# Attention in two chunks with a carried state, row normalising on ACT in both layers, and a new order of work in the first stage and around the change of layers

## The chip, the cores and the metric

The kernel runs on one core of a Trainium2 chip. The metric is the device time of one execution in microseconds (us), lower is better. The engines are called PE (TensorE, matrix products), ACT (ScalarE, activations), DVE (VectorE), POOL (GpSimd) and SP (SyncE, which issues most DMAs).

## The reference

Eight sequences of 512 tokens with 128 features pass two layers. Each layer normalises its rows, computes a sequence branch `s` and a mixture-of-experts branch `g`, and adds the product of both to `x`:

```python
xn = _layernorm(x)
s = _L0_attn_ref(xn, ...)            # h[t] = a[t] * h[t-1] + sigmoid(g[t]) * tanh(v[t]), a scan over 512 tokens
g = _silu(_L0_ffn_ref(xn, ...))      # 8 experts in 4 groups, best group, F = 256
x = x + s * g
xn = _layernorm(x)
s = _L1_attn_ref(xn, ...)            # linear attention, features elu(x) + 1, causal
g = _silu(_L1_ffn_ref(xn, ...))      # 8 experts, top 2, hidden 128, and one shared expert
x = x + s * g
```

The linear attention of the reference goes in chunks of C tokens and carries a sum of keys and of key-value products from one to the next (the denominator is the same with ones for the values):

```python
A = where(mask, einsum('bcd,bsd->bcs', qi, ki), 0)
num = einsum('bcs,bse->bce', A, vi) + einsum('bcd,bde->bce', qi, kv_sum)
kv_sum = kv_sum + einsum('bcd,bce->bde', ki, vi)
```

## The kernel before

Each engine has its own instruction stream, written out by hand, and the streams meet through counted semaphores: `.then_inc(s["c_xn"], 1)` raises one, `eng.wait_ge(s["c_xn"], k + 1)` holds the engine, and with it everything behind that line in its stream, until the count is reached. The names `wait(eng, name, value)` are the same wait, left out for values that are zero or less. P is 128, TPS = 4 row tiles make up a sequence, SEQS = 8.

*First stage.* For each sequence q, DVE takes the mean and variance (`stats`), POOL makes `rstd` and `nmr` (minus mean times rstd), and the rows are normalised: ACT does six sequences (`normalise`, L475, four Identity activations), DVE two (`normalise`, L1167, sequences 1 and 2, listed in `ON_DVE`). PE turns the rows (`turn_xn`, L700), ACT copies them out (`xnT_out`), PE routes (`route`), ACT takes the routers' tanh. DVE finds each token's group and its place in the sorted order (`groups`, `usable`, `counts`, `slots`), and POOL scatters rows with indirect DMAs. The recurrence of a sequence is `rec_project` on PE, `rec_tanh` on ACT, `rec_value` and `rec_scan` on DVE, `rec_turn` on PE, `rec_out` on ACT.

*Expert stage of layer 0.* PE, ACT and DVE each run `late_slot(n)` for 35 sorted row tiles (SORTED). Extra work is hung on numbered slots: at `T_GY` = (21, 27) ACT takes the Silu of the rows that POOL gathered back for sequences 0 and 1, and from `T_TURN` = 25 on layer 1 is prepared for sequence 0 (turned, values, query, key, scores of the router).

*Layer 1.* The loop `for j in range(SEQS)` with `for u in range(SLOTS)` inside (18 slots) runs on PE, ACT, DVE and POOL. Slot u holds on PE one `gate_up(j, u)` (L878, three matmuls of 512 columns) and, for odd u, one `unit_down` (L892). DVE scales each slot's result (`scaled`, L1357; `shared_hidden`, L1351, for the shared expert), ACT takes the Silu (`unit_silu`, L610), POOL multiplies (`hidden1`, L421). Three buffers and three PSUM banks rotate (RING), so a late DVE holds PE's next `gate_up`. Hung on the slots are: the attention of sequence j (`scores` L861, `masked` L1327, `attend` L865, all four row tiles against all earlier ones), the router's rest for sequence j + 1 (`softmax_exp`, `ranks` L1279, `scored` L1289), and the preparation of the sequence after it: gathered rows (`gated`, `added`), `stats1`, `variances` on DVE, `normalised` on POOL (L400), `turn_xn1`, `values`, `query`, `key` on PE, and their copies and `relu` on ACT. `feature_exp` and `query_or_key` (POOL, L416) make the features. PE, ACT and DVE switch j together; which instruction comes first on an engine is the order in which the loop body lists them. For the first sequence (j = 0) other slots hold, as sequence 1 is prepared there at the start.

## Time and profile before

| | us |
|---|---|
| runs | 432.27 (median of 3; 431.64 to 440.02) |
| profiled execution | 433.57 |
| its span | 431.5 |
| busy in the span: PE | 393.0 (91%) |
| DVE | 285.0 (66%) |
| POOL | 239.5 (56%) |
| ACT | 210.3 (49%) |
| first stage, from 0 to 62.2 | 62.2 |
| expert stage of layer 0, to 182.7 | 120.5 |
| change of layers and j = 0, to 219.9 | 37.2 |
| j = 1 to j = 7 and the end | 211.6 |

Times in the rows below are us from the span's start unless marked ns. PE is the matmul part of TensorE and PEld its weight loads, which overlap. A row of a timeline gives start, length, engine, line, operation, the tiles it writes and reads, how many like it follow in one piece, and in brackets the idle time ahead of it with what ended that. A row of the windows gives the stretch, its length, the busy time of PE, PEld, DVE, ACT and POOL with the number of instructions, then the granted clock of PE as a share of full speed, the busy share of the DMA engines and GB/s. A row of the lines gives the count, the busy time in us and the mean of one in ns, and then the idle time ahead of them. The chain goes back from the last instruction through what released each.

### The profile page before, as it was taken

Reading aid. Unit: us, or ns where it says so; the run is one execution under the profiler, and the core shown is the slowest. Engines: PE = TensorE matmul, PEld = TensorE weight load, DVE = VectorE, ACT = ScalarE, POOL = GpSimd, SP = SyncE. Lnnn points to the kernel's source line nnn. Section 1 sums busy time; section 2 is a strip of 40 time slices with the busy share of each in tenths; the row PEclk is TensorE's granted clock in tenths of the full one; section 3 lists DMA queues with packets and bytes.
Section 4 is the critical chain, followed back from the end, with each engine's and each line's share of the span. In section 5 each row is a group of like instructions: output and inputs, shape, how many; then the busy total and the mean of one; then the engine's idle time right before and its main releaser. Section 6 shows DMA issues by size and latency. Waiting matters only on the chain.

```text
span 431.5 us, 6122 instructions
## 1 busy us (share of the span) xinstructions
PE 393.0 (91%) x1837; PEld 283.1 (66%) x1837; DVE 285.0 (66%) x736; ACT 210.3 (49%) x399; POOL 239.5 (56%) x235
## 2 busy tenths in 40 slices
PE   8979779999996989788899999999999999999995
PEld 6664347988885978654667557556656656676672
DVE  6978944333333455239589699599598697776553
ACT  3766764455543576475183372462462552642211
POOL 4547784700042530334958958958949949475352
PEclk9869886999996999989999999999999999999999
DMA  8994312500041000260330240330510600603200
GB/s 230 249 399 163 93 49 64 137 0 2 2 124 24 2 24 2 100 213 0 106 118 0 62 185 0 91 156 0 188 58 0 236 11 1 222 0 130 92 26 24
DMA packets 26591, 38.64 MB, mean 90 GB/s; under 512 B 2496, under 2 KB 22848, under 8 KB 24128
## 3 DMA queue, kind: packets, MB, share of 16 engines
q1 hardware_dynamic: 24512, 34.03, 24.1%
q0 software_dynamic: 2048, 4.23, 3.2%
q8 instruction: 16, 0.26, 0.3%
q14 instruction: 15, 0.12, 0.1%
HBM read 29.20 MB, written 9.05 MB: 89 GB/s over the span
## 4 chain that ended last, share of the span: by engine, by line
PE 59%; DVE 11%; issue 10%; ACT 8%; POOL 8%; another core or an unknown queue 2%; DMA 1%; POOLq 0%; DVEq 0%; ACTq 0%
PE ps L899 8%; PE ps L809 7%; PE ps L888 5%; PE ps L890 5%; PE ps L889 5%; PE ps L791 4%; POOL xn L406 4%; DVE ahead L1282 4%; PE ps L792 4%; PE ps L793 3%; PE ps L819 3%; PE ps L730 3%; DVE gu L1367 2%; PE ps L846 2%; PE ps L862 2%
## 5 line engine op out<-in xcount | busy, mean ns | idle before, releaser
L424 POOL TENSOR_TENSOR gu<-gu 128x512 f32<-128x512 f32 x64 | 83.3, 1307 | 61.6 <-DVE gu L1367 61.4
L617 ACT ACTIVATE gu<-gu 128x512 f32<-128x512 f32 x64 | 40.4, 631 | 114.4 <-DVE gu L1367 114.1
L888 PE MATMUL ps<-xc_round,w_round 128*128 128x512 f32 x144 | 87.7, 609 | 4.4 <-DVE gu L1355 4.0
L899 PE MATMUL ps<-gu,w2s 128*128 128x512 f32 x144 | 74.1, 597 | 2.5 <-POOL gu L424 2.5
L1367 DVE TENSOR_TENSOR gu<-ps,w_raw 128x512 f32<-128x512 f32 x64 | 44.0, 687 | 21.9 <-PE ps L890 20.4
L890 PE MATMUL ps<-xc_round,w_rest 128*128 128x512 f32 x144 | 57.0, 396 | 0.0
L889 PE MATMUL ps<-xc_rest,w_round 128*128 128x512 f32 x144 | 56.8, 394 | 0.0
L389 POOL DMA_INDIRECT xnT<-sorted_y,slot x32 | 31.4, 983 | 44.8 <-DMA sorted_y<-sorted_sb 36.9
L1223 DVE TENSOR_TENSOR sx_rest<-ps,sx_round 128x128 fp32r<-128x128 f32 x35 | 10.2, 292 | 65.8 <-ACT sx_round L549 64.0
L558 ACT COPY h0T<-ps 128x512 f32<-128x512 f32 x35 | 20.5, 587 | 50.8 <-PE ps L819 43.4
L888 PEld LDWEIGHTS ps<-xc_round,w_round 128*128 128x128 f32 x144 | 27.4, 190 | 26.7 <-issue 15.0
L809 PEld LDWEIGHTS ps<-w0d,h0T 128*128 128x128 f32 x280 | 37.4, 196 | 10.0 <-issue 7.2
L809 PE MATMUL ps<-w0d,h0T 128*128 x280 | 38.1, 280 | 6.3 <-ACT sorted_sb L562 6.3
L379 POOL DMA_INDIRECT sorted_rows<-sorted_sb,slot x32 | 34.7, 1083 | 15.6 <-issue 9.1
L791 PE MATMUL ps<-w_round,sx_round 128*128 x70 | 36.2, 518 | 5.0 <-DVE sx_rest L1223 4.2
L889 PEld LDWEIGHTS ps<-xc_rest,w_round 128*128 128x128 f32 x144 | 27.5, 191 | 16.7 <-issue 15.1
L899 PEld LDWEIGHTS ps<-gu,w2s 128*128 128x128 f32 x144 | 26.5, 188 | 11.7 <-POOL gu L424 5.7
L1367 DVE TENSOR_TENSOR gu<-ps,w0d 128x512 f32<-128x512 f32 x32 | 22.0, 689 | 16.2 <-PE ps L890 16.2
L1233 DVE SCALAR_TENSOR_TENSOR h<-sg,sorted_sb,ps 128x256 f32<-128x256 f32 x70 | 30.2, 473 | 2.4 <-ACT sg L554 1.8
L890 PEld LDWEIGHTS ps<-xc_round,w_rest 128*128 128x128 f32 x144 | 27.2, 189 | 6.3
L792 PE MATMUL ps<-w_round,sx_rest 128*128 x70 | 29.3, 418 | 0.0
L793 PE MATMUL ps<-w_rest,sx_round 128*128 x70 | 29.0, 414 | 0.0
(185 smaller groups left out, 783.3 us busy)
## 6 DMA issues: line engine op xcount, KB each, us to landing
w_raw<-score_rows SPq DMA_DIRECT2D x8, 1024.0 KB
sorted_sb<-score_rows SPq DMA_DIRECT2D x4, 1024.0 KB
w0d<-score_rows SPq DMA_DIRECT2D x4, 1024.0 KB
sorted_rows<-zero_rows SPq DMA_DIRECT2D x1, 2340.0 KB, 16.2
xa<-in_x SPq DMA_DIRECT2D x8, 256.0 KB, 4.6
w_raw<-in_gate_up SPq DMA_DIRECT2D x1, 2048.0 KB, 13.3
out_x<-xa SPq DMA_DIRECT2D x7, 256.0 KB
sorted_sb<-sorted_rows SPq DMA_DIRECT2D x1, 1690.0 KB, 8.7
```

Source lines behind the costliest of these rows:

```text
L379: pool.indirect_dma_start(sorted_rows, bass.IndirectOffsetOnAxis(ap=slot[:, t:t + 1], axis=0), rows[:, t, :], None).then_inc(scattered[h], 16)
L424: pool.tensor_tensor(gu[:, e % RING, 1, :], gu[:, e % RING, 0, :], gu[:, e % RING, 1, :], ALU.mult).then_inc(s["m_h"], 1)
L617: nc.scalar.activation(gu[:, e % RING, 0, :], gu[:, e % RING, 0, :], ACT.Silu).then_inc(s["m_sg"], 1)
L791: pe.matmul(bank, sx_round[:, par, :], w0_round[:, c], start=True, stop=False)
L792: pe.matmul(bank, sx_rest[:, par, :], w0_round[:, c], start=False, stop=False)
L793: return pe.matmul(bank, sx_round[:, par, :], w0_rest[:, c], start=False, stop=True)
L809: last = pe.matmul(ps[:, 6, 0:P], h0T[:, par, c * P:(c + 1) * P], w0d[:, bass.ds(g + c * P, P)], start=(c == 0), stop=(c == HC - 1))
L888: pe.matmul(bank, w13_round[:, c], xc_round[par][:, :], start=True, stop=False)
L889: pe.matmul(bank, w13_round[:, c], xc_rest[par][:, :], start=False, stop=False)
L890: pe.matmul(bank, w13_rest[:, c], xc_round[par][:, :], start=False, stop=True).then_inc(s["m_gu"], 1)
L899: pe.matmul(ps[:, 3, :], w2s[:, w * P:(w + 1) * P], gu[:, e % RING, 1, :], start=(e == 0), stop=(e == E1)).then_inc(s["m_y"], 1)
L1367: nc.vector.tensor_tensor(gu[:, e % RING, part, :], ps[:, BANKS[u % RING], :], spread[j % 2][(e - 1) // (E1 // 2)][:, c:c + SEQ], ALU.mult ...
```

## The change

- The attention goes in two chunks of two row tiles (CHUNK = 2). `scores` and `masked` stay inside a chunk; the second chunk takes the first one's part from a state: PE turns the first two tiles of keys (`turn_keys`), ACT copies them (`keys_out`), PE multiplies them with the values (`sum_state`), ACT copies the state of 128x129 (`state_out`), and `attend` takes two products with it in place of four with earlier tiles. They are hung on slots 2 to 6 (6 to 9 in j = 0).
- ACT normalises all sequences in the first stage. In layer 1 POOL makes only `rstd1` and `nmr1` (`scales`), and ACT applies them (`normalised`, at slot 11, for sequence 0 at slot T_TURN − 1 = 26 of the expert stage and for sequence 1 at slot 34).
- Around the change of layers `T_GY` is (23, 27) and `T_TURN` 27, `feature_exp(0)` stands in slot 1 of j = 0, and PE issues the first two `gate_up` (AHEAD) before the last two `down` of the expert stage.
- In the first stage DVE takes all `stats` first and `groups(1)` before `rec_value(0)`, and the orders of ACT and PE are changed.
- In layer 1 `ranks` moves from slot 0 to 1, behind `masked` and `shared_hidden`; `turn_xn1`, `values`, `query`, `key` and their copies move one slot back; on POOL `query_or_key` for keys stands behind `hidden1(j, 1)` and for queries behind `hidden1(j, 4)`, with waits for the keys' transposes and for `attend`.

The diff, cut to its core:

```diff
...
 NR = GROUPS + GROUPS * EPG
-T_GY = (21, 27)
-T_TURN = 25
+T_GY = (23, 27)
+T_TURN = 27
...
 PLACE_BANKS = (3, 7)
-ON_DVE = (1, 2)
...
 BANKS = (0, 1, 7)
-SCORE_BANKS = (6, 4, 4, 6)
-SCORES_AT = (0, 2, 4, 4)
-MASKED_AT = (1, 3, 5, 6)
-FIRST_SCORES_AT = (5, 6, 7, 8)
-FIRST_MASKED_AT = (6, 7, 8, 9)
+CHUNK = TPS // 2
+SCORE_BANKS = (6, 6, 4, 4)
+SCORES_AT = (0, 0, 2, 2)
+MASKED_AT = (1, 1, 3, 3)
+FIRST_SCORES_AT = (5, 5, 6, 6)
+FIRST_MASKED_AT = (6, 6, 7, 7)
+KEYS_AT, STATE_AT = 3, 6
+FIRST_KEYS_AT, FIRST_STATE_AT = 7, 9
 RING = 3
+AHEAD = 2
...
-            def normalised(k):
+            def scales(k):
                 pool.wait_ge(s["c_var"], k + 1)
+                wait(pool, "c_xn", k)
                 pool.tensor_tensor(rstd1[:, :], var1[:, :], minus_half[:, 0:TPS], ALU.pow).then_inc(s["c_rstd"], 1)
-                pool.wait_ge(s["c_rstd"], k + 1)
-                wait(pool, "c_turned", k)
-                for t in range(TPS):
-                    last = pool.tensor_scalar(xn1[:, t, :], xa[:, TPS * k + t, :], mv1[:, t, 0:1], rstd1[:, t:t + 1],
-                                              ALU.subtract, ALU.mult)
-                last.then_inc(s["c_xn"], 1)
+                pool.wait_ge(s["c_rstd"], 2 * k + 1)
+                pool.tensor_tensor(nmr1[:, :], nmr1[:, :], rstd1[:, :], ALU.mult).then_inc(s["c_rstd"], 1)
...
                 wait(pool, "c_a", TPS * k)
+                wait(pool, ("c_num", "c_keys")[i], k)
...
             gather(1)
-            normalised(0)
+            scales(0)
...
             gather(2)
-            normalised(1)
+            scales(1)
...
                 hidden1(j, 1)
-                if j + 1 < SEQS:
-                    query_or_key(j + 1, 0)
+                if 0 < j < SEQS - 1:
+                    query_or_key(j + 1, 1)
                 hidden1(j, 2)
-                if j + 1 < SEQS:
-                    query_or_key(j + 1, 1)
...
                 if j + 2 < SEQS:
-                    normalised(j + 2)
+                    scales(j + 2)
+                if j == 0:
+                    query_or_key(1, 1)
                 hidden1(j, 4)
+                if 0 < j < SEQS - 1:
+                    query_or_key(j + 1, 0)
...
                     gather(PSEQ[0] + j, slice(0, 2))
+                if j == 0:
+                    query_or_key(1, 0)
...
             normalise(0)
+            normalise(1)
             xnT_out(0)
+            normalise(2)
...
             xnT_out(2)
+            normalise(3)
             router_tanh(0)
-            normalise(3)
...
             normalise(7)
-            act.wait_ge(s["bias0_ready"], 1)
-            rec_tanh(0)
...
             router_tanh(1)
+            act.wait_ge(s["bias0_ready"], 1)
+            rec_tanh(0)
             act.wait_ge(s["experts0_in"], 16)
+            rec_tanh(1)
             round_w0(0)
-            rec_tanh(1)
...
+            def normalised(k):
+                act.wait_ge(s["c_rstd"], 2 * (k + 1))
+                wait(act, "c_turned", k)
+                for t in range(TPS):
+                    last = nc.scalar.activation(xn1[:, t, :], xa[:, TPS * k + t, :], ACT.Identity, bias=nmr1[:, t:t + 1],
+                                                scale=rstd1[:, t:t + 1])
+                last.then_inc(s["c_xn"], 1)
...
                 nc.scalar.copy(scoreT[:, :], ps[0:TPS * E1, bank, 0:P]).then_inc(s["c_scoreT_out"], 1)
+            def keys_out(j):
+                act.wait_ge(s["c_keys"], j + 1)
+                wait(act, "c_state", j)
+                nc.scalar.copy(key_rows[:, :, :], ps[:, 5, 0:CHUNK * P].rearrange("p (t d) -> p t d", d=P)).then_inc(s["c_keys_out"], 1)
+            def state_out(j):
+                act.wait_ge(s["c_state"], j + 1)
+                wait(act, "c_num", j)
+                nc.scalar.copy(state[:, :], ps[:, 5, 0:P + 1]).then_inc(s["c_state_out"], 1)
...
                     relu(0, 0, 5)
-                if n == T_TURN + 6:
+                if n == T_TURN + 5:
                     relu(0, 1, 5)
+                if n == T_TURN + 7:
+                    scoreT_out(0, 5)
+                    normalised(1)
...
             result_late(SORTED - 1)
-            feature_exp(0)
...
                         unit_silu(j, 0)
+                    if u == 11 and k + 1 < SEQS:
+                        normalised(k + 1)
...
                         unit_silu(j, u // 2)
+                    if u == (KEYS_AT if j > 0 else FIRST_KEYS_AT):
+                        keys_out(j)
+                    if u == (STATE_AT if j > 0 else FIRST_STATE_AT):
+                        state_out(j)
...
                         round_of(k)
+                    if u == 1 and j == 0:
+                        feature_exp(0)
...
                             gy_silu(k + 1)
-                        if u == 13:
+                        if u == 14:
                             xn1T_out(k + 1, 6)
-                        if u == 15:
+                        if u == 16:
                             relu(k + 1, 0, 6)
-                        if u == 16:
+                        if u == 17:
...
             def scores(j, sr):
-                pe.matmul(ps[:, SCORE_BANKS[sr], 0:SEQ - sr * P], kT[:, sr * P:(sr + 1) * P], qT[:, sr * P:SEQ],
+                stop = (sr // CHUNK + 1) * CHUNK * P
+                o = sr % CHUNK * CHUNK * P
+                pe.matmul(ps[:, SCORE_BANKS[sr], o:o + stop - sr * P], kT[:, sr * P:(sr + 1) * P], qT[:, sr * P:stop],
                           start=True, stop=True).then_inc(s["c_a"], 1)
+            def turn_keys(j):
+                if j + 1 < SEQS:
+                    pe.wait_ge(s["c_relu"], 2 * (j + 2))
+                for t in range(CHUNK):
+                    last = pe.transpose(ps[:, 5, t * P:(t + 1) * P], kT[:, t * P:(t + 1) * P], ident)
+                last.then_inc(s["c_keys"], 1)
+            def sum_state(j):
+                pe.wait_ge(s["c_keys_out"], j + 1)
+                for t in range(CHUNK):
+                    last = pe.matmul(ps[:, 5, 0:P + 1], key_rows[:, t, :], vo[:, j % 2, t, :], start=(t == 0), stop=(t == CHUNK - 1))
+                last.then_inc(s["c_state"], 1)
...
                 pe.wait_ge(s["c_at"], TPS * (j + 1))
-                if j + 1 < SEQS:
-                    pe.wait_ge(s["c_relu"], 2 * (j + 2))
-                    if j > 0:
-                        pe.wait_ge(s["c_scoreT_out"], j + 2)
+                if 0 < j < SEQS - 1:
+                    pe.wait_ge(s["c_scoreT_out"], j + 2)
+                pe.wait_ge(s["c_state_out"], j + 1)
                 for c in range(TPS):
-                    o = (c % 2) * (P + 1)
-                    for sr in range(c + 1):
-                        last = pe.matmul(ps[:, (2, 5)[c // 2], o:o + P + 1], at[:, sr, c * P:(c + 1) * P], vo[:, j % 2, sr, :],
+                    o = (c % CHUNK) * (P + 1)
+                    to, first = ps[:, (2, 5)[c // CHUNK], o:o + P + 1], c // CHUNK * CHUNK
+                    if first > 0:
+                        pe.matmul(to, qT[:, c * P:(c + 1) * P], state[:, :], start=True, stop=False)
+                    for sr in range(first, c + 1):
+                        last = pe.matmul(to, at[:, sr, c * P:(c + 1) * P], vo[:, j % 2, sr, :],
...
                     key(0, 5)
-                if n == T_TURN + 7:
+                if n == T_TURN + 6:
...
                     turn_scores(0, 5)
+            pe.wait_ge(s["w13_split"], 2 * (PAIRS + 1))
+            for u in range(AHEAD):
+                pe.wait_ge(s["f_sg"], SORTED - (SORTED - 1 + u) % 2)
+                gate_up(0, u)
...
             pe.wait_ge(s["f_y"], SORTED)
-            pe.wait_ge(s["w13_split"], 2 * (PAIRS + 1))
...
                 for u in range(SLOTS):
-                    gate_up(j, u)
+                    if j > 0 or u >= AHEAD:
+                        gate_up(j, u)
...
                                     pe.wait_ge(s["c_relu"], 2 * k + 1)
-                            if sr == 2:
-                                pe.wait_ge(s["c_at"], TPS * j + 2)
-                            if sr == 3:
-                                pe.wait_ge(s["c_at"], TPS * j + 1)
                             scores(j, sr)
+                    if u == (KEYS_AT if j > 0 else FIRST_KEYS_AT) - 1:
+                        turn_keys(j)
+                    if u == (STATE_AT if j > 0 else FIRST_STATE_AT) - 1:
+                        sum_state(j)
...
                         pe.wait_ge(s["m_gf"], j)
-                        pe.wait_ge(s["c_at"], TPS * j + 3)
+                        pe.wait_ge(s["c_at"], TPS * (j + 1))
...
-            def normalise(q):
-                dve.wait_ge(s["rstds"], q + 1)
-                for t in range(TPS * q, TPS * (q + 1)):
-                    last = nc.vector.tensor_scalar(rows[:, t, 0:P], xa[:, t, :], rstd[:, t:t + 1], nmr[:, t:t + 1],
-                                                   ALU.mult, ALU.add)
-                last.then_inc(s["normed_dve"], 1)
-            stats(0)
-            stats(1)
-            stats(2)
-            normalise(1)
-            normalise(2)
-            dve.wait_ge(s["attn0_in"], 32)
-            nc.vector.tensor_scalar(a0bh[:, :], a0b[:, :], 0.5, None, ALU.mult).then_inc(s["bias0_ready"], 1)
-            stats(3)
-            stats(4)
-            stats(5)
-            stats(6)
+            for q in range(SEQS):
+                stats(q)
...
             groups(0)
-            stats(7)
...
                 link(last)
+                nc.vector.tensor_scalar(nmr1[:, :], mv1[:, :, 0], -1.0, None, ALU.mult)
...
             def masked(j, sr):
-                dve.wait_ge(s["c_a"], TPS * j + sr + 1)
+                dve.wait_ge(s["c_a"], TPS * j + (sr // CHUNK + 1) * CHUNK)
                 wait(dve, "c_num", j)
-                w = SEQ - sr * P
-                nc.vector.tensor_tensor(at[:, sr, sr * P:SEQ], ps[:, SCORE_BANKS[sr], 0:w], cst[:, C_CAUSAL:C_CAUSAL + w],
-                                        ALU.mult).then_inc(s["c_at"], 1)
+                w = (CHUNK - sr % CHUNK) * P
+                o = sr % CHUNK * CHUNK * P
+                nc.vector.tensor_tensor(at[:, sr, sr * P:sr * P + w], ps[:, SCORE_BANKS[sr], o:o + w],
+                                        cst[:, C_CAUSAL:C_CAUSAL + w], ALU.mult).then_inc(s["c_at"], 1)
...
                             scored(1)
-                    elif u == 0 and k < SEQS:
+                    elif u == 1 and k < SEQS:
...
```

## Rows read from the trace of the kernel before

**Rows 1.** Windows by stage: us, busy us of each engine, PEclk, DMA share

```profile
0.00:62.20 62.20, 51.60 (x197) 32.27 (x197) 50.15 (x203) 42.01 (x79) 37.88 (x51) 0.86 0.67 203
...
182.70:219.90 37.20, 31.90 (x128) 21.35 (x129) 23.34 (x58) 19.70 (x29) 22.01 (x21) 0.95 0.37 125
```

**Rows 2.** Windows by sequence of layer 1: j = 1, 2, 6

```profile
219.99:250.90 30.91, 29.92 (x127) 20.27 (x126) 25.75 (x55) 14.47 (x23) 23.46 (x22) 1.00 0.18 61
...
250.90:281.80 30.90, 28.88 (x123) 19.35 (x122) 25.71 (x54) 14.18 (x22) 23.47 (x22) 1.00 0.22 77
...
374.50:399.60 25.10, 25.10 (x106) 17.52 (x105) 18.00 (x35) 10.65 (x16) 15.24 (x13) 1.00 0.24 86
```

**Rows 3.** Timeline of PE, j = 2, 3: start, us, line, idle

```profile
271.62 0.66 PE L839 MATMUL ps<-cst,xn 128*128 128x128 f32 x4 [1.01 <-POOL xn L406]
...
286.62 0.50 PE L888 MATMUL ps<-xc_round,w_round 128*128 128x512 f32 x1 [1.00 <-DVE gu L1355]
```

**Rows 4.** Timeline of POOL, j = 2 and 3

```profile
268.44 3.13 POOL L406 TENSOR_SCALAR xn<-xa,mv,rstd 128x128 f32<-128x128 f32 x4
...
281.52 2.51 POOL L424 TENSOR_TENSOR gu<-gu 128x512 f32<-128x512 f32 x2
```

**Rows 5.** Timeline of DVE, expert stage and j = 3

```profile
158.91 0.43 DVE L1282 TENSOR_TENSOR ahead<-lg 128x256 f32<-128x256 f32 x1
...
280.94 3.39 DVE L1282 TENSOR_TENSOR ahead<-lg 128x256 f32<-128x256 f32 x1
```

**Rows 6.** Chain that ended last, through j = 6: start, us

```profile
374.63 0.86 PE ps L862 x2
...
376.19 0.86 PE ps L899 x2
...
377.74 0.65 PE ps L862 x2
...
380.64 0.65 PE ps L862 x4
...
385.20 0.44 PE ps L904 x4
...
386.33 2.23 PE ps L874 x20
...
388.56 0.23 PE ps L888
```

**Rows 7.** Lines by form: count, busy us, mean ns, idle before

```profile
L478 ACT ACTIVATE sorted_sb<-xa,nmr,rstd 128x128 f32<-128x128 f32 x24 | 9.8, 484 | 4.7 <-POOL nmr L369 4.7
...
L1170 DVE TENSOR_SCALAR sorted_sb<-xa,rstd,nmr 128x128 f32<-128x128 f32 x8 | 2.2, 342 | 0.4 <-POOL nmr L369 0.4
...
L694 ACT ACTIVATE gf<-ps 128x256 f32<-128x256 f32 x2 | 0.7, 381 | 2.7 <-PE ps L899 2.7
```

**Rows 8.** Timeline of ACT: gathers, change of layers, j = 2

```profile
133.33 0.58 ACT L558 COPY h0T<-ps 128x512 f32<-128x512 f32 x1 [6.06 <-remote]
...
182.69 1.28 ACT L603 ACT_TABLE_LOAD   x1
...
254.06 1.28 ACT L617 ACT_TABLE_LOAD   x1
```

**Rows 9.** Timeline of PE: gathers, change of layers

```profile
121.44 1.05 PE L809 MATMUL ps<-w0d,h0T 128*128 x8
...
127.12 1.05 PE L809 MATMUL ps<-w0d,h0T 128*128 x8
...
134.33 2.07 PE L809 MATMUL ps<-w0d,h0T 128*128 x8 [4.21 <-ACT sorted_sb L562]
...
142.72 1.05 PE L809 MATMUL ps<-w0d,h0T 128*128 x8
...
181.22 1.15 PE L809 MATMUL ps<-w0d,h0T 128*128 x8 [1.03 <-ACT sorted_sb L562]
...
187.48 1.99 PE L846 MATMUL ps<-vg_w,xn1T 128*128 128x136 f32 x8 [1.96 <-ACT xn1T L583]
```

More of the change, by code:

```diff
@@ L181, in gated_recurrent_moe_two_layers @@
         rstd1 = sb("rstd1", [P, TPS])
+        nmr1 = sb("nmr1", [P, TPS])
         xn1 = sb("xn1", [P, TPS, P])
@@ L197, in gated_recurrent_moe_two_layers @@
         den = sb("den", [P, TPS])
+        key_rows = sb("key_rows", [P, CHUNK, P])
+        state = sb("state", [P, P + 1])
         s1 = sb("s1", [P, TPS, P])
@@ L235, in gated_recurrent_moe_two_layers @@
         names = """dummy_set warm ident_in consts_in attn0_in attn1_in experts0_in down0_in experts1_in zeroed zero_tile pool_const
-            chain vars rstd_at rstds normed_act normed_dve turned xnT_ready routed scored
+            chain vars rstd_at rstds normed turned xnT_ready routed scored
             counted placed tot_out slots_ready group_ready bias0_ready bias1_ready
@@ L240, in gated_recurrent_moe_two_layers @@
             c_gy c_var c_rstd c_xn c_turned c_xT c_round c_rest w13_split c_q c_k c_relu c_expq c_qkT
-            c_v c_lg c_lgm c_exp c_scores c_scoreT c_scoreT_out c_a c_at c_num c_s1
+            c_v c_lg c_lgm c_exp c_scores c_scoreT c_scoreT_out c_a c_at c_keys c_keys_out c_state c_state_out c_num c_s1
             m_gu m_free m_sg m_h m_y m_gf m_gfT m_of m_xo score_stored""".split()
@@ L259, in part_of @@
             return 0 if q < PSEQ[0] else 1
-        def normed_by(eng, q):
-            if q in ON_DVE:
-                eng.wait_ge(s["normed_dve"], ON_DVE.index(q) + 1)
-            else:
-                eng.wait_ge(s["normed_act"], q + 1 - sum(d < q for d in ON_DVE))
         def seq_of(tiles, q):
@@ L375, in scatter @@
                 pool.wait_ge(s["slots_ready"], h + 1)
-                for q in range(PSEQ[0]) if h == 0 else (SEQS - 1,):
-                    normed_by(pool, q)
+                pool.wait_ge(s["normed"], sum(PSEQ[:h + 1]))
                 for t in range(P0[h], P0[h] + PT[h]):
@@ L479, in normalise @@
                                                 scale=rstd[:, t:t + 1])
-                last.then_inc(s["normed_act"], 1)
+                last.then_inc(s["normed"], 1)
             def xnT_out(q):
@@ L627, in _ @@
                 late_slot(n)
-                if n == T_TURN + 8:
-                    scoreT_out(0, 5)
                 if n == TURN_AFTER:
@@ L637, in _ @@
                     gy_silu(1)
+                if n == T_TURN - 1:
+                    normalised(0)
                 if n == T_TURN:
@@ L700, in turn_xn @@
             def turn_xn(q):
-                normed_by(pe, q)
+                pe.wait_ge(s["normed"], q + 1)
                 if q >= 3:
@@ L761, in _ @@
             route(3)
+            turn_xn(5)
             place(0)
-            turn_xn(5)
             route(4)
@@ L995, in _ @@
                     if k + 1 < SEQS:
-                        if u == 12:
+                        if u == 13:
                             turn_xn1(k + 1, 6)
-                        if u == 13:
+                        if u == 14:
                             if j == 0:
@@ L1005, in _ @@
                             values(k + 1, 1, 2)
-                        if u == 14:
+                        if u == 15:
                             query(k + 1, 6)
-                        if u == 15:
+                        if u == 16:
                             key(k + 1, 5)
@@ L1195, in _ @@
             left_over()
+            dve.wait_ge(s["attn0_in"], 32)
+            nc.vector.tensor_scalar(a0bh[:, :], a0b[:, :], 0.5, None, ALU.mult).then_inc(s["bias0_ready"], 1)
             dve.wait_ge(s["attn1_in"], 16 * 4)
@@ L1198, in _ @@
             nc.vector.tensor_scalar(bv_cols[:, :], ones, a1b[:, 2:3], None, ALU.mult).then_inc(s["bias1_ready"], 1)
+            groups(1)
+            usable(1)
             rec_value(0)
             rec_scan(0)
-            groups(1)
-            usable(1)
             weights_of_groups(1)
@@ L1416, in _ @@
                             variances(k + 1)
-                        if u == 14:
+                        if u == 15:
                             values_out(k + 1, 0, 4)
-                        if u == 15:
+                        if u == 16:
                             values_out(k + 1, 1, 2)
```

## The prediction

> **What bounds the kernel now.** I read the windows of the stages first. TensorE (PE) is the busiest engine in both stages shown; it idles 10.6 us (62.20 − 51.60) in the first stage and 5.3 us (37.20 − 31.90) in the change of layers, where ACT, DVE and POOL are each busy little over half [rows 1]. The windows of layer 1's sequences come next: a middle one (j = 2 to 5, all alike) lasts 30.90 us with 28.88 us of PE work, j = 1 lasts 30.91 with 29.92, and j = 6, which prepares no next sequence, has no gap at all [rows 2]. So layer 1 is set by PE's own work plus some 2.0 us of waiting in a middle sequence. PE's timeline shows this as two gaps: 1.01 us ahead of the transposes of the normalised rows, on POOL's last normalising instruction, and 1.00 us ahead of a gate_up, on DVE's shared hidden product (L1355) [rows 3]. Both occur in four sequences, and one of them in j = 1. POOL's timeline shows the cause of the first: four multiplies from 268.44, behind rstd, together 3.13 us, right in front of the transposes [rows 4]. The second is in DVE's timeline: the subtraction of `ranks` takes 0.43 us in the expert stage and 3.39 us at 280.94, where POOL's two products at 281.52 run [rows 4, 5]; L1355, which frees PE's bank, is queued behind it.
>
> **The attention.** Prices are from the chain through j = 6, where PE never waits [rows 6]. Now: scores of 512, 384 and 256 + 128 columns, 0.86 + 0.65 + 0.65 = 2.16 us. After: twice 256 + 128, 2 × 0.65 = 1.30. The ten products with the values cost 2.23, so 0.223 each; eight cost 1.78. Saved: 0.86 + 0.45 = 1.31. Added: two transposes at 0.44 / 4 each, 0.22, and two state products, 129 columns like the ten, 0.45. Net −0.64; with the transposes hidden in part among their neighbours up to −0.70; I take **−0.68**. ACT gets two copies more, at most 0.38 us each (the 256-column L694 [rows 7]); DVE masks 768 columns for 1280.
>
> The new waits: PE's `sum_state` at slot 5 waits for ACT's copy of the transposed keys, `attend` at slot 8 for the copy of the state. Behind them stand all later gate_ups, so every engine. In a middle sequence, counted from 250.90 (scores of slot 0): ACT is through with softmax, Exp and the table load for Silu at 254.06 + 1.28, which is 4.4 [rows 8]; one Silu and the copy end near 5.5. PE reaches `sum_state` after five gate_ups at 0.70 (three passes at 0.23), three downs at 0.86, scores at 1.30 and two transposes at 0.22 [rows 6], which is 7.6. Slack 2.1 us; behind it lie three gate_ups and two downs, 3.8 us, until the state is wanted. I cost both waits at nothing here.
>
> **ACT normalises in layer 1.** POOL keeps rstd and a small product and loses 3.13 us a sequence; ACT takes four Identities, at most 4 × 0.48 = 1.9 us [rows 7], at slot 11. There ACT is idle over half of the time (14.18 of 30.90 busy [rows 2]); the Silu behind them comes up to 1.9 us later, and POOL's product behind that, which a ring of three buffers covers. The rows are ready 1 us earlier (3.13 against 1.9 plus the small product), and PE's transposes come a slot later, 0.70 or more: 1.7 us against a gap of 1.01, which goes. Values, query, key and relu shift by one slot too; the last relu then ends about 1 us into the next sequence, ahead of its readers (Exp, `turn_keys`). I take that as covered.
>
> **Ranks later.** At slot 1, behind masking and shared hidden, `ranks` no longer stands ahead of L1355: the second gap of 1.00 goes at its place. What is late next if POOL holds it again: the scaling of slots 2 and 3, hence Silu, keys, state. POOL's products end at 281.52 + 2.51 = 284.03, 2.2 us into the sequence [rows 4]; `ranks` now starts about 2 us in (scores 0.65 and gate_up 0.70 on PE, then shared hidden). The query and key sums on POOL, which would follow there, move behind hidden 1 and hidden 4. So a block should be short; the bound is a full one, 3.39 − 0.43 = 3.0 against some 2 us of slack, 1 us per sequence.
>
> Middle sequences: j = 2 to 5, 4 × (0.68 + 2.02) = 10.8; j = 1, 0.68 + 0.99 = 1.7; together **−12.5** (bounds −3.4, where all gaps come back, and −16, where the small overlaps that I leave out go as well). j = 6 and 7, 2 × 0.68: **−1.4**.
>
> **The change of layers.** Before, ACT loads Exp's table ahead of layer 1's first Silu (1.28 us at 182.69 [rows 8]); PE waits 1.96 us, and eight value products then take 1.99 us [rows 9]. The granted clock of this stretch is 0.95 [rows 1], so up to 0.05 × 37.2 = 1.9 us lie in slow work. After, two gate_ups fill the waits at the last downs (1.03 us at 181.22 [rows 9]) and Exp comes in slot 1. To be had: 5.3 + 1.9 + 1.0 + 0.68 = 8.9. Against it, in j = 0 the keys are transposed at slot 6 and wanted at slot 8, and ACT's softmax and Exp of sequence 1, with a table load each way, lie at slot 6: a wait of about 1.96 again with slow work behind it, 3.9. So **−5.0** (bounds −2, −9). In the expert stage ACT normalises sequence 0 inside one late slot: 0 to 1.9, its full price; **+0.5**, as a slot has idle ACT time.
>
> **The gathers.** T_GY moves two slots back. Late slots start 2.84 us apart (121.44 to 127.12 are two), but the three steps from 127.12 to 142.72 take 15.60 instead of 8.52: 7.1 us lost [rows 9]. PE waits for an ACT copy there, and ACT had waited 6.06 us on something that the trace calls remote [rows 8]. The Silu of the gathered rows, which is moved, stands behind that copy and not ahead of it, so the rows don't say that it is the cause. Bounds 0 and −7.1, and nothing nearer to either: **−3.5**.
>
> **The first stage.** ACT gains eight normalising activations and DVE loses eight at 342 ns [rows 7]; DVE's stats run in one go, so the later sequences' scales come earlier; one rec_tanh leaves ACT's early stretch. ACT has a reserve (42.01 of 62.20 busy [rows 1]). **−1.0** (bounds −3, +3.9).
>
> **A rule against it.** ACT's Identity of 128x128 takes 484 ns, DVE's multiply-add 342 [rows 7]. The Trainium skill (ScalarE: Activation LUTs, Rules for kernel authors) has multiply and add go to VectorE, not ScalarE; on the single price the trace agrees. By the rule the first stage would be worse off, as rival C prices from the rows; by the idle shares it is not.
>
> **Sum.** −12.5 − 1.4 − 5.0 + 0.5 − 3.5 − 1.0 = −22.9 on the profiled execution's 433.57: 410.7. That execution lies 1.3 above the median of 432.27, so **409 us**.
>
> **Rivals.**
> A. The gather loss goes wholly (3.6 more) and the change of layers is clean (3.9 more): 402. For it: the loss lies where T_GY lay. Against: the wait is called remote.
> B. The gaps come back in another form: POOL runs while `ranks` does, or a copy is late. All of 4 × 2.02 + 0.99 = 9.1 is lost: 418. For it: 3.39 against 0.43 [rows 5], and a start of `ranks` within 0.2 us of POOL's end. Against: POOL has 3 us less to do. The Trainium skill (SBUF — State Buffer, SBUF: two separate sides) calls the port pair that VectorE and GpSimd share an exclusive lock for the whole instruction; the two rows agree, and by it `ranks` is blocked whenever it meets a POOL product.
> C. ACT becomes the bound of the first stage: eight Identities, 8 × 0.48 = 3.9, in place of −1.0: 414.
> D. The gather loss stays whole: 3.5 more, 412.5.
> E. Slower. In every sequence PE waits for the keys' copy. I price a stall between the two waits that stand in PE's rows: 1.96 and 4.21 us, with about 1.0 of slow work behind each (eight products of 2.07 for 1.05 at 134.33 [rows 9]), so 4.1; eight are 33: 442. It decides once a stall costs over 22.9 / 8 = 2.9, that is once the copy is 2.1 + 1.9 = 4 us later than worked out. For it: two table loads on ACT in front. Against: 2.1 us of slack, and ACT half idle.
>
> **Chances.** The forecast as it stands (404 to 415) 0.47, A 0.16, B 0.17, C 0.08, D 0.08, E 0.04. The range leaves out E, the upper part of B's spread and the lower part of A's: 399 to 420. A change within 2% (8.6 us, so from 423.6 on) can hardly be told from none; only B together with C or D reaches that, 0.06. Slower: E, 0.04. Faster: 0.90.
>
> **What would show it.** Right: middle sequences of 28.2 us, no PE gap ahead of the transposes or behind L1355, the subtraction of `ranks` at 0.4 us; under 2 us of PE idle in the change of layers. Wrong: PE idle released by the copies of keys or state; a subtraction of 3 us again; a first stage beyond 62.2; late slots still 7 us short where the gathers run.

## The result and the profile after

| | before | after |
|---|---|---|
| median of 10 runs, us | 432.64 (430.26 to 455.46) | 423.96 (419.94 to 429.08) |
| profiled execution, us | 433.57 | 415.82 |
| its span | 431.5 | 413.8 |
| first gate product of the expert stage | 62.29 | 63.39 |
| last down product of the expert stage | 181.22 | 181.90 |
| PE, DVE, POOL, ACT busy | 393.0, 285.0, 239.5, 210.3 | 384.9, 267.0, 217.6, 228.3 |

The changed kernel is faster, by some 2%: its time is 0.978 of that before (95% interval 0.973 to 0.983; that it is more than 2% is not shown). Its median of 423.96 lies 15 us above the 409 that was forecast, and above the end of the range. One thing has to be known to read the numbers: the executions of this kernel differ among themselves, so that the ratios here take of each kernel only the runs within 1.5% of its shortest, and the profiled execution, like one more outside of the ten (414.55), is shorter than all ten timed ones. Where the spread comes from is the subject of the experiments below.

In the profiled executions 17.7 us are gained, and all of it behind the expert stage (the change of layers and layer 1 lose 18.4 us, the first stage grows by 1.1, the expert stage loses 0.4). The windows of the changed kernel, columns as in [rows 1]; first the first stage and the change of layers, then two middle sequences, which answer to [rows 2]:

```profile
0.00:63.39 63.39, 53.75 (x197) 34.81 (x198) 48.07 (x195) 44.76 (x87) 36.56 (x50) 0.84 0.65 197
183.40:216.10 32.70, 29.80 (x126) 20.51 (x126) 23.16 (x58) 21.95 (x36) 20.60 (x18) 0.95 0.43 156
220.40:248.61 28.21, 28.02 (x126) 19.68 (x125) 22.66 (x55) 16.03 (x29) 20.62 (x18) 1.00 0.27 94
248.61:276.79 28.18, 28.01 (x125) 19.68 (x124) 22.63 (x55) 16.03 (x29) 20.62 (x18) 1.00 0.26 94
```

A middle sequence lasts 28.2 us instead of 30.90 and is nearly all PE work. The chain through the attention of j = 2 (L922 are the products with values, L920 those with the state, L895 the scores of j = 3):

```profile
257.01 0.67 PE ps L922 x6
257.68 0.22 PE ps L920 x2
257.90 0.22 PE ps L922 x2
258.12 0.22 PE ps L920 x2
258.35 0.45 PE ps L922 x4
...
273.40 0.65 PE ps L895 x4
```

Eight products cost 1.78 us and a pair of scores 0.65, as worked out from [rows 6]. The two gaps of [rows 3] are gone. In PE's timeline the transposes of the normalised rows (L870) and the state products (L908) have no idle time ahead of them in j = 2, the page has none ahead of any gate product (L936), and in DVE's timeline `ranks` (L1320) is short (it was 3.39 in [rows 5]):

```profile
252.63 0.61 PE L908 MATMUL ps<-vo,key_rows 128*128 128x129 f32 x4
...
264.67 0.60 PE L870 MATMUL ps<-cst,xn 128*128 128x128 f32 x4
```

```profile
L936 PE MATMUL ps<-xc_round,w_round 128*128 128x512 f32 x144 | 83.6, 581 | 0.0
```

```profile
247.37 0.42 DVE L1320 TENSOR_TENSOR ahead<-lg 128x256 f32<-128x256 f32 x1
```

What was not gained lies ahead of layer 1. PE's timeline of the changed kernel in the first two expert slots, around slot 20 and in j = 0; then ACT's and POOL's in the second slot and DVE's in the first stage:

```profile
63.39 0.49 PE L822 MATMUL ps<-w_round,sx_round 128*128 x1 [2.21 <-DVE sx_rest L1260]
...
70.37 1.05 PE L840 MATMUL ps<-w0d,h0T 128*128 x8
71.26 0.60 PE L850 MATMUL ps<-cst,h 128*128 128x128 f32 x4
...
77.13 1.15 PE L840 MATMUL ps<-w0d,h0T 128*128 x8 [3.09 <-ACT sorted_sb L565]
...
128.78 1.06 PE L840 MATMUL ps<-w0d,h0T 128*128 x8
...
135.38 1.15 PE L840 MATMUL ps<-w0d,h0T 128*128 x8 [3.58 <-issue]
...
140.11 1.07 PE L840 MATMUL ps<-w0d,h0T 128*128 x8
...
142.96 1.06 PE L840 MATMUL ps<-w0d,h0T 128*128 x8
...
198.15 1.23 PE L908 MATMUL ps<-vo,key_rows 128*128 128x129 f32 x4 [1.99 <-ACT key_rows L624]
```

```profile
76.14 0.58 ACT L561 COPY h0T<-ps 128x512 f32<-128x512 f32 x1 [4.32 <-remote]
```

```profile
74.14 0.96 POOL L378 DMA_INDIRECT sorted_rows<-sorted_sb,slot  x1 [0.30 <-issue]
```

```profile
24.29 0.17 DVE L1134 COPY tot<-ps 128x8 f32<-128x8 f32 x1 [4.74 <-PE ps L755]
```

From 128.78 to 142.96 three steps take 14.18 us, 5.7 more than 8.5, where 7.1 were lost before [rows 9]. The second slot takes 6.76 (70.37 to 77.13) instead of some 2.84: ACT waits until 76.14 for transposes that start at 71.26 (L850), and goes on 1.0 us after the last scatter on POOL. DVE idles 4.74 us for `place(0)`, which the change put behind `turn_xn(5)`. In j = 0 PE waits 1.99 us for the copy of the keys, as the forecast had it.

The long second slot is not all loss, as the first slot has become shorter. The same rows of the kernel before, then the windows from the first gate product to the first down product, of before and of the changed kernel:

```profile
62.29 0.79 PE L791 MATMUL ps<-w_round,sx_round 128*128 x1 [2.77 <-DVE sx_rest L1223]
...
72.72 1.05 PE L809 MATMUL ps<-w0d,h0T 128*128 x8
...
75.55 1.05 PE L809 MATMUL ps<-w0d,h0T 128*128 x8
```

```profile
62.29:72.72 10.43, 9.66 (x29) 7.25 (x30) 3.97 (x8) 3.29 (x8) 7.21 (x8) 0.55 0.16 53
```

```profile
63.39:70.37 6.98, 6.21 (x29) 4.50 (x30) 3.70 (x8) 2.61 (x6) 5.46 (x6) 1.00 0.19 60
```

Here the granted clock was 0.55 before and 1.00 after, and the first gate product takes 0.79 against 0.49 us. Up to the second down product the two slots take 13.74 us after and 13.26 before, so only 0.5 is lost in both together. This clock isn't the same in every execution: in experiment 9, the changed kernel again, the same stretch takes 9.25 us at 0.63. What sets it no run here shows.

### The profile page after: what moved, and what is told of

Read it like the earlier page. It is cut to its first block, busy times and chain, and to the rows that moved or that the text cites. A ratio compares the mean times of both kernels' runs of the same rounds, so it can differ in the third digit from the quotient of the medians.

```text
span 413.8 us, 6221 instructions
## 1 busy us (share of the span) xinstructions
PE 384.9 (93%) x1853; PEld 283.5 (69%) x1853; DVE 267.0 (65%) x736; ACT 228.3 (55%) x455; POOL 217.6 (53%) x211
## 4 chain that ended last, share of the span: by engine, by line
PE 68%; DVE 13%; issue 7%; ACT 7%; POOL 1%; another core or an unknown queue 1%; DMA 1%; POOLq 0%; DVEq 0%; ACTq 0%
PE ps L947 11%; PE ps L938 6%; PE ps L937 6%; PE ps L936 6%; PE ps L840 6%; PE ps L822 4%; PE ps L824 4%; PE ps L823 3%; PE ps L761 3%; PE ps L850 3%; PE ps L922 3%; PE ps L745 2%; PE ps L877 2%; DVE score L1334 2%; DVE pr L1331 2%
## 5 line engine op out<-in xcount | busy, mean ns | idle before, releaser
L936 PE MATMUL ps<-xc_round,w_round 128*128 128x512 f32 x144 | 83.6, 581 | 0.0
L822 PE MATMUL ps<-w_round,sx_round 128*128 x70 | 34.8, 497 | 5.0 <-DVE sx_rest L1260 4.8
L936 PEld LDWEIGHTS ps<-xc_round,w_round 128*128 128x128 f32 x144 | 27.6, 192 | 15.3 <-issue 12.1
L824 PE MATMUL ps<-w_rest,sx_round 128*128 x70 | 28.1, 402 | 0.0
L823 PE MATMUL ps<-w_round,sx_rest 128*128 x70 | 28.1, 401 | 0.0
```

What stands on the lines that cost most here:

```text
L822: pe.matmul(bank, sx_round[:, par, :], w0_round[:, c], start=True, stop=False)
L823: pe.matmul(bank, sx_rest[:, par, :], w0_round[:, c], start=False, stop=False)
L824: return pe.matmul(bank, sx_round[:, par, :], w0_rest[:, c], start=False, stop=True)
L936: pe.matmul(bank, w13_round[:, c], xc_round[par][:, :], start=True, stop=False)
```

## The experiments

Each is the changed kernel with one edit unless another base is named. "Steps" are the distances between the down products of expert slots.

**1. `place(0)` ahead again.**

```diff
-            turn_xn(5)
             place(0)
+            turn_xn(5)
```

> Undoes one line of the new first-stage order: on PE, place(0) stands again ahead of turn_xn(5). In the changed kernel DVE idles 4.74 us ahead of 24.29 on this product, and the first scatter starts at 29.48 (26.73 before the change). Theory (place(0) waits behind rows that ACT normalises late): the first scatter starts 2 to 3 us earlier, the last one ends before 73.5 instead of 76.1, the 3.09 us wait of PE at 77.13 shrinks below 1 us, and the first gate product (63.39) comes 1 to 2.5 us earlier; 4 to 6 us in all. Rival (the recurrence on PE and ACT sets the end of the stage, the scatters are hidden): the first scatter is earlier, but the first gate product and the span move by less than 1 us.

Measured: 413.87 us median (411.64 to 418.84), 0.954 of before (0.949 to 0.959). In its profile the first scatter starts at 28.30 (29.48 in the changed kernel), less early than expected, and the first gate product at 62.24. The second slot takes 4.54 instead of 6.76, but the first one 9.27 instead of 6.98, at a granted clock of 0.63 instead of 1.00; the second down product comes at 76.05 instead of 77.13. So in the rows this order costs 1.1 us, yet the median falls by 10: more than these rows account for.

**2. Gathers spread, one for each slot.**

```diff
                 for t in range(TPS * b + part.start, TPS * b + part.stop):
+                    if b < 2:
+                        pool.wait_ge(s["f_hT"], 19 + t)
```

> The first eight gathers on POOL no longer follow one another at once: each waits for one more expert slot of PE (about 2.85 us apart). In the changed kernel PE loses 5.7 us from 128.78 to 142.96 while POOL issues them in one burst (125.06 to 134.9), although the Silu of the gathered rows was moved two slots back. Theory (the burst itself holds PE's completions): the steps between expert slots stay within 3.3 us there and 4 to 5.7 us are gained. Rival (PE is held by something that only falls together with the burst, such as its own code or the Silu of the gathered rows): a step of 5 us or more remains near slot 20 or at the Silu, and the span moves by less than 1.5 us.

Measured: 418.49 us (410.47 to 425.17). The steps where the gathers run are all 2.82 to 3.18: the loss of 5.7 is gone there. The two slots behind them take 6.16 and 4.35 instead; `scales(0)` on POOL now stands behind the last gather. The burst holds PE; spread this thin it makes another wait. This profiled execution was a long one, and shows where its time goes. ACT's timeline of it, then PE's:

```profile
56.29 0.69 ACT L499 ACTIVATE td<-ps,a0bh 128x512 f32<-128x512 f32 x1 [3.61 <-remote]
...
61.99 0.69 ACT L499 ACTIVATE td<-ps,a0bh 128x512 f32<-128x512 f32 x1 [2.78 <-remote]
...
67.69 0.69 ACT L499 ACTIVATE td<-ps,a0bh 128x512 f32<-128x512 f32 x1 [2.29 <-remote]
```

```profile
71.32 0.79 PE L824 MATMUL ps<-w_round,sx_round 128*128 x1 [4.69 <-issue]
```

The first gate product comes at 71.32 instead of 63.39. Each time ACT waits for a product of the recurrence that PE's rows show as through, while POOL issues the second part's scatters. The first slot behind it takes 9.98 us at a granted clock of 0.59, where the profile of the changed kernel has 6.98 at 1.00.

**3. `ranks` in slot 0 again.**

```diff
-                    elif u == 1 and k < SEQS:
+                    elif u == 0 and k < SEQS:
                         ranks(k)
```

> Undoes one part of the change: ranks stands in slot 0 again, ahead of masking and shared hidden. Theory of the prediction (ranks, held while POOL runs its two products, delays shared hidden and so a gate product): the subtraction of ranks takes 2.5 to 3.4 us instead of 0.42 and the period of a middle sequence rises from 28.18 to 29.2 or more, some 4 to 6 us in all. Rival (POOL's lighter load alone would have removed the gap): the subtraction stays under 1.5 us and the period within 0.3 us of 28.18.

Measured: 422.90 us (417.07 to 426.77). The subtraction takes 2.97 us in every middle sequence, ahead of a gate product PE waits 0.50 us for L1394 (shared hidden), and the period is 28.84 instead of 28.18. The mechanism holds, at two thirds of the 1.00 of [rows 3]. DVE's timeline, then POOL's and PE's:

```profile
271.92 2.97 DVE L1320 TENSOR_TENSOR ahead<-lg 128x256 f32<-128x256 f32 x1
```

```profile
272.08 2.52 POOL L421 TENSOR_TENSOR gu<-gu 128x512 f32<-128x512 f32 x2
```

```profile
277.11 0.50 PE L936 MATMUL ps<-xc_round,w_round 128*128 128x512 f32 x1 [0.50 <-DVE gu L1394]
```

**4. POOL normalises again, from sequence 2 on** (the slots of the transposes stay as changed).

```diff
                 pool.tensor_tensor(nmr1[:, :], nmr1[:, :], rstd1[:, :], ALU.mult).then_inc(s["c_rstd"], 1)
+                if k > 1:
+                    pool.wait_ge(s["c_rstd"], 2 * k + 2)
+                    wait(pool, "c_turned", k)
+                    for t in range(TPS):
+                        last = pool.tensor_scalar(xn1[:, t, :], xa[:, TPS * k + t, :], rstd1[:, t:t + 1], nmr1[:, t:t + 1],
+                                                  ALU.mult, ALU.add)
+                    last.then_inc(s["c_xn"], 1)
...
-                    if u == 11 and k + 1 < SEQS:
+                    if u == 11 and k < 1:
                         normalised(k + 1)
```

> Undoes one part of the change: from sequence 2 on POOL applies rstd and the mean's product itself (four multiplies, 3.1 us), and ACT no longer does it. Theory of the prediction (the place of the normalising on POOL held PE for 1.01 us; one slot more for the transposes is not enough alone): POOL has 3.1 us more in each sequence, PE waits 0.3 to 1.0 us ahead of the transposes and 28.18 becomes 28.5 to 29.2. Rival (moving the transposes one slot back was enough): the period stays at 28.18.

Measured: 422.11 us (421.68 to 426.64). The period is 29.03, 0.85 more. PE waits not ahead of the transposes but ahead of a down product for POOL's hidden product, in front of which POOL now normalises (1.75 us here, not the 3.13 of [rows 4]):

```profile
267.00 1.13 PE L954 MATMUL ps<-gu,w2s 128*128 128x512 f32 x2 [0.15 <-POOL gu L428]
```

So moving the transposes takes the gap away from its old place, but POOL's load then costs at another. Of the 0.85 this row shows 0.15; where the rest lies was not traced. This profile has a long first stage too: its first gate product comes at 68.10, and ACT waits 3.58 and 1.58 us ahead of it for products that are through.

**5. Without the second part's scatters** (all but the first of 20 left out).

```diff
-                sp.wait_ge(scattered[h], 16 * PT[h])
+                sp.wait_ge(scattered[h], 16 * (PT[h] if h == 0 else 1))
+                wait(sp, "f_hT", 3 * h)
...
-                for t in range(P0[h], P0[h] + PT[h]):
+                for t in range(P0[h], P0[h] + (PT[h] if h == 0 else 1)):
```

> Leaves work out: of the 20 scatters of the second part only the first is issued (the rows of those sorted tiles stay zero), so POOL's burst ends some 24 us earlier; all else is the changed kernel. In two executions of its variants the first gate product came at 68 and 71 us instead of 63.4, with ACT waiting 2 to 4 us several times for products of PE that were long through. Theory (PE's completions reach the other engines late while POOL issues scatters back to back, in some executions more than in others): the first gate product comes at 60 to 62.5, the 3.09 us wait of PE in the second expert slot is gone, and the executions lie within 5 us of each other (changed kernel: 412.5 to 427 spans) at 408 or less. Rival (the clock or the order of the first stage makes the spread): spread of 10 us and more stays, and the first gate product stays at 63 or later in slow ones.

Measured: 412.95 us (410.33 to 414.70), with those sorted rows left at zero and the load of the second part held until the third slot. The first gate product comes at 62.25 although `place(0)` stands late, the second slot takes 2.83 (the first 9.27, at a granted clock of 0.63), and the executions lie within 4.4 us. The gathers still lose (steps 7.34 and 5.48), so the time stays above 408.

```profile
62.25 0.50 PE L823 MATMUL ps<-w_round,sx_round 128*128 x1 [2.27 <-DVE sx_rest L1261]
```

**6. The Silu at slot 21 again** (`T_GY = (21, 27)`).

> Undoes one part of the change: the Silu of the gathered rows of sequence 0 stands at expert slot 21 again (23 in the changed kernel). Theory (the burst holds PE, not the Silu): the loss between slots 19 and 23 stays at 5.5 to 7.1 us. Rival of the prediction (the Silu at slot 21 waits for the rows, so that moving it gains): the loss rises from 5.7 to 9 us or more.

Measured: one execution, 414.65 us. The steps are 7.32, 4.55 and 2.85, a loss of 6.2 for 5.7. That is no more than the profiles differ by among themselves: the ten that issue these eight gathers in one burst, before and after, lose 4.2 to 7.4 us there, and experiment 9, the changed kernel unaltered, 6.3. Where the Silu stands is not seen to matter.

**7. Both repairs**: experiment 1, and the gathers spread a little thicker.

```diff
+                    if b < 2:
+                        pool.wait_ge(s["f_hT"], 19 + 5 * t // 8)
```

> The two repairs together: place(0) ahead of turn_xn(5) as before, and the first eight gathers spread over five expert slots (two, two, one, two, one), so that POOL is through one slot earlier than when each waited for a slot of its own, and the rows for sequence 0 are normalised in time. Theory (gather burst holds PE 5.7 us; place(0) costs 1 to 4): steps between expert slots stay under 3.5 us near slot 20 and 27, time 405 to 409, steadily under 0.95 of the kernel before. Rival (pairs of gathers already hold PE): steps of 4 us and more remain near slots 20 to 23, time 411 to 414.

Measured: 409.72 us, all six runs between 408.92 and 410.59, 0.944 of before (0.940 to 0.948), just above what was expected. Steps near slot 20 are 3.49 and 2.93, so 0.7 us are lost instead of 5.7. POOL's rows show the gathers as four back to back, then one, two and one: four in one piece cost little.

```profile
131.26 1.15 PE L842 MATMUL ps<-w0d,h0T 128*128 x8 [0.48 <-ACT sorted_sb L567]
```

The scatters are still a full burst here, and the second slot takes 6.93; all the same no execution is long.

**8. Both repairs, scatters in pairs.**

```diff
+                    if h == 1 and 2 <= t - P0[h] < 12:
+                        pool.wait_ge(s["rec_scan"], 2 + (t - P0[h]) // 2)
```

> As the one with both repairs, and ten of the 20 scatters of the second part go in pairs behind DVE's recurrence scans (about 3 us apart) instead of back to back. Theory (a burst of scatters holds PE's completions, pairs do not): waits of ACT for PE between 46 and 62 us are under 1.6 us each, the executions lie within 6 us, median 2 to 5 us under the kernel with both repairs. Rival (the scatters are the bound themselves): the last scatter ends 2 us or more later, the ninth expert slot waits for its rows, and the time is equal or longer.

Measured: 411.36 us (410.50 to 413.06). No gain: with both repairs there is no long execution left to mend, and the third slot takes 4.95 instead of 3.37.

**9. The changed kernel itself**, beside the next two.

> The changed kernel itself once more, on the chip of the next two. Theory (a first stage whose length differs between executions, by PE completions held in the scatter burst): times spread over 10 us and more, median 420 to 426, and in the profile the first gate product lies at 63 to 71 us, its delay standing in waits of ACT for PE ahead of it. Rival (one chip or one call was slow): median 414 to 416, spread below 4 us.

Measured: 426.42 us (416.42 to 433.40), and once more the profiled execution, 416.42, is the shortest (so it is in experiments 3 and 4; why, no run shows). Its first gate product comes at 64.77. The spread belongs to the kernel.

**10. The kernel before, gathers in pairs.**

```diff
+                    if b < 2:
+                        pool.wait_ge(s["f_hT"], 19 + t // 2)
```

> The kernel before with the first eight gathers in pairs, a pair for each expert slot, and nothing else. Theory (the burst of gathers holds PE in the old kernel too, and the change only moved the Silu behind it): the three steps from 127 to 143 us, 15.6 us before, become 8.5 to 9.5, and the time falls by 5 to 7 us in the undisturbed executions. Rival (the old loss was the early Silu): a wait at slot 21 remains, and less than 3 us are gained.

Measured: 441.33 us (435.99 to 448.09), no gain in time. In its profile the three steps take 3.56, 3.47 and 3.33, so 1.8 lost instead of 7.1; but its first gate product came at 74.04 (62.29 before), which hides it. POOL's rows show four gathers back to back, a pause of 1.79 us and four more, and not pairs. The cause at the gathers is confirmed in the rows alone.

**11. Both repairs, state one slot later in j = 0.**

```diff
-FIRST_KEYS_AT, FIRST_STATE_AT = 7, 9
+FIRST_KEYS_AT, FIRST_STATE_AT = 7, 10
```

> The kernel with both repairs, and in j = 0 the state products stand one slot later (9 instead of 8), its copy with them. In j = 0 PE waits 2.01 us there for the copy of the keys, which stands behind two table loads. Theory (only the place is wrong): the wait falls under 0.6 us, attend waits under 0.5 us, 1 to 2 us gained on 409.7. Rival (the copy's lateness only moves on to attend): no gain beyond 0.5 us.

Measured: 408.93 us (408.42 to 410.68), 0.943 of before (0.936 to 0.950), the fastest version of all, though 0.8 under experiment 7 is hardly more than the spread. PE's wait at the state products falls from 2.01 to 0.45, and `attend` waits 1.29 instead: about half of the lateness moved on.

```profile
192.24 0.71 PE L910 MATMUL ps<-vo,key_rows 128*128 128x129 f32 x4 [0.45 <-ACT key_rows L626]
...
194.93 0.91 PE L924 MATMUL ps<-vo,at 128*128 128x129 f32 x6 [1.29 <-ACT state L631]
```

**12. The changed kernel with the scatters in pairs only** (the edit of experiment 8).

> The changed kernel, and of it only this is altered: ten of the 20 scatters of the second part go in pairs behind DVE's recurrence scans instead of back to back; place(0) and the gathers stay as the change has them. Theory (the burst of scatters makes the first stage long in part of the executions): the executions lie within 6 us instead of 17, median 413 to 417 (426.4 for the changed kernel on the last chip, 424.0 on the first). Rival (pairs hold PE as well, or place(0) alone makes it): spread of 10 us and more stays, median 420 or more.

Measured: 416.59 us, all six between 414.62 and 417.88, 0.963 of before (0.960 to 0.966). With all work kept, the long executions are gone. The first gate product comes at 62.32, with `place(0)` late as in the changed kernel; DVE still idles 4.28 us for it.

```profile
62.32 0.49 PE L824 MATMUL ps<-w_round,sx_round 128*128 x1 [2.26 <-DVE sx_rest L1262]
```

**13. The kernel before without the second part's scatters.**

> The kernel before, with work left out: of the 20 scatters of the second part only the first is issued (those rows stay zero). Theory (the same burst makes the kernel before long in part of its executions, 440 to 456 against 430 to 434): no execution above 434, spread under 6 us. Rival (the long executions come from elsewhere): some executions at 440 or more.

Measured: 430.39 us, all twelve runs between 427.32 and 432.61, where the kernel before had 430.97 to 450.86 beside it. The kernel before has the same trouble.

## Why the prediction was wrong

- **Attention, and the two gaps of layer 1** ("−12.5" and "−1.4"): right. From the scores of j = 1 to the end, 210.4 us became 197.0, 13.5 less for 13.9 forecast. Experiment 3 brings the second gap back, with 0.66 us a sequence instead of 1.00. Experiment 4 does not bring the first one back at its place, but shows with 0.85 us a sequence that POOL's normalising costs. The Trainium skill (SBUF — State Buffer, SBUF: two separate sides) has the shared port pair as an exclusive lock, held for the whole instruction by the one that starts first. That the subtraction is held agrees, 2.97 us in experiment 3 against 0.42; but its row starts at 271.92, ahead of POOL's products at 272.08, and still it ends behind them, so who gets the pair is not decided here by the order of the starts.
- **The change of layers** ("−5.0"): −4.9 (181.22 to 221.09 became 181.90 to 216.84), in part by luck. The wait for the keys was foreseen, 1.99 for 1.96. But PE idles 2.9 us where under 2 was the sign of being right, with a wait of 0.76 for ACT that the sum did not have, and of the two waits of 1.03 at the last down products (178.59 and 181.22 before) the two `gate_up` fill one; the last still waits 1.03 at 181.90.
- **The gathers** ("−3.5", between 0 and −7.1): failed, −1.4 in the profile, and even that lies within what the profiles differ by (experiment 6). The doubt in the text was right, the value was not: rival D, with a cause that no part of the prediction named. POOL's burst of eight indirect DMAs holds PE's completions back; moving the Silu back shows no effect on it (experiment 6), and spreading the burst removes it (2, 7 and, in the rows, 10).
- **The first stage** ("−1.0"): failed, +1.1, on the side of rival C, but not by the price of ACT's Identities. Without the burst of scatters or with it thinned the stage ends, by the first gate product, at 62.25 and 62.32 (experiments 5 and 12), against 62.29 before: the idle shares promised a gain that isn't there. The 1.1 us on top come from the burst together with the late `place(0)`, for either edit alone takes them away (experiment 1: 62.24). By the Trainium skill's rule (ScalarE: Activation LUTs, Rules for kernel authors) the multiplies on ACT would be the loss; in experiment 1 they stay on ACT and the stage ends at 62.24, so that price does not show.
- **The first expert slots** were not in the sum. The later scatters hold ACT in the second one, which takes 6.76; against that the first one is 3.45 us shorter at the higher granted clock, so that 0.5 is lost. The rest of the expert stage is 0.5 longer, as forecast for ACT's normalising there, though nothing separates its parts.
- **"That execution lies 1.3 above the median, so 409"**: the step that failed most. The terms alone give 433.57 − 22.9 = 410.7 against 415.8 profiled, 5 us off; 8 us more lie between the profiled execution and the median, and the last 1.7 are this step itself with its rounding. That one profiled execution stands for the kernel was taken for granted. The three runs on record, 431.64 to 440.02, already spread by 8 us. Leaving the burst of scatters out or thinning it takes the spread from 17 us (experiment 9) and 20 (the runs of before beside experiment 13) to 3 to 5 (experiments 5, 12, 13). The changed kernel unaltered did not run beside experiments 5 and 12; for the kernel before, both stand side by side. So without the whole burst there are no long executions. That they are long in the first stage is read from the profiles of experiments 2, 4 and 10 alone, as no long execution of the changed kernel itself was profiled; in the first two of them the lower granted clock in the first slot behind it, 0.59 and 0.54 against 1.00, goes with 3.0 and 3.6 us more, and six products of the recurrence that otherwise take 2.74 us take 3.82 and 5.08 once. Whether the lower clock is only a result of the waits no run separates.

The burst does not do it alone. Experiments 7 and 11 keep it whole, with `place(0)` ahead and the gathers spread, and their executions lie within 1.7 and 2.3 us. Experiment 1, with `place(0)` ahead only, lies between (411.64 to 418.84); its scatters start 1.2 us earlier, and that this is the reason is only argued.

## What to carry to other kernels

Take the spread of the runs into a forecast: where timed runs differ by as much as the gain that is at stake, look for the stage that can vary before one profiled execution is used as the base of a sum. A burst of indirect DMAs on POOL can cost time on engines that have nothing to do with them; in this kernel it paid to spread the eight gathers, and spreading them one by one was too much (experiment 2). When a small product feeds a chain on another engine, as `place(0)` does, ask what the chain starts: its later place cost 1.1 us here because of the burst behind it, and nothing at the first gate product where that burst was thinned. A slot that has become longer should be read together with its neighbours and the granted clock, before it is called a loss.

## What the runs showed of the hardware

While POOL issues indirect DMAs one behind the other (about 1.26 us each), other engines can see PE's completions some 3 to 5 us late: in the second slot of the changed kernel the transposes that ACT waits for start at 71.26, their rows end at 71.86, and ACT goes on at 76.14. The waits that this makes are told as "remote" or "issue". It is not in every burst alike: the gathers showed it in every profile in which they came as a burst of eight, the scatters of the first stage in part of the executions. By which path the completions are held, no run here shows.
